# Half-array matmuls, late sums and row-wise scaling in a four-stage convolution kernel

## The chip, the cores and the metric

The kernel runs on one NeuronCore of a Trainium2 chip. The metric is the device time of one execution in microseconds. Three timed executions of the kernel before gave 6993.24, 6999.34 and 6999.97 us; the median is 6999.34 us.

## The reference

The input is a float32 batch of 8 images with 128 channels and 64 x 64 pixels. Four layers follow each other, each behind a normalisation and with a residual; the change touches the first two.

Layer 0 splits the channels. The upper 64 go through a 3 x 3 convolution. The lower 64 go through a state-space block, token by token over the 4096 pixels of an image:

```
t  = (x_id @ expand_w) @ concat_w + concat_b
xs, z = split(layernorm(t) @ in_w + in_b)
xc = silu(conv1d(xs, 3 taps));   dt, B, C = project(xc)
h  = exp(dt * A) * h + dt * B * xc        # 16 states per channel
y  = (sum over the 16 states of h * C + xc * D) * silu(z)
out = relu(t + y @ out_w + out_b)
```

Layer 1 normalises its input per group and then sweeps over the image in four directions. In each sweep a line is updated from the line before it: `new = cur + relu(conv1d(prev, w))`, with 9 taps and 128 x 128 channels. Layers 2 and 3 (two convolutions with a gate, and a deformable convolution) are not touched.

## The kernel before, in words

The program runs three stages one after the other: L0 (`layer0`), L1 (`layer1`, with `group_norm_scales` ahead of it) and L2 (`layers2_and_3`). All engines wait for each other between stages.

**L0.** Each image is cut into 8 chunks of 512 tokens, 64 chunks in all. A chunk has 16 steps, n = 0 to 15, one for each state. Each engine runs an instruction stream written by hand, in which `chunk` issues the work of step n and the tables `PE_AT`, `ACT_AT`, `POOL_AT`, `CONV_AT`, `SUM_AT` and `LATE_SUM_AT` say which other parts ride in which step. Semaphores alone couple the engines. In a step:

- PE (TensorE) broadcasts a row of B into PSUM tile `pB`, four slots, three steps ahead (`spread_B`, L841, an FP32R matmul), then adds weighted states into `pY` with an identity matmul (`sum_state`, L830, FP32), then does other FP32 matmuls of 128 x 512: three taps of the 1-D convolution (L570), the gate input (L576), two projections (L579, L583), centring (L559) and variance (L563) of a chunk two ahead, and the 3 x 3 convolution as `direct` (L847), three `pairs` (L850) and two `low` taps (L852). `project_out` (L835) finishes a chunk.
- DVE (VectorE) multiplies `pB` by dt*x (`product`, L963) and scans one state (L973). Once per chunk, in `gated` (L955), it multiplies the finished `pY` of the previous chunk by silu(z); it waits for that chunk's last sum.
- POOL (GpSimd) multiplies a state by C (`weigh`, L935) into an eight-slot ring, and does seven other elementwise operations per chunk, among them `result` (L940), which adds the residual, and the path to dt (L685 to L697).
- ACT (ScalarE) computes the decays (L896), activations and normalisations; `direct_term` (L884) preloads `pY` for the next chunk after `gated`.

States 0 to 13 of a chunk are summed in its own steps 4 to 15, states 14 and 15 in steps 0 and 1 of the next chunk. `gated` stands after scan 2, `project_out` in step 3, `result` on ACT in step 4 and on POOL in step 6. SP (SyncE) issues the DMAs in order; the results go to a scratch tensor in HBM.

**From L0 to L1.** The large tile `G.X` holds all 8 images, but in L0 six of its slots serve as rings for states and decays. Images 0 and 1 are read back from the scratch tensor during L0 (`KEEP = 2`). At its end SP issues `reload` of images 2 to 6, the last store, waits for all stores, and issues image 7. Only then does L1 begin.

**L1.** Eight images form two groups of four. ACT loads and splits the weights into a high and a low part (`split`; the low part on POOL, L190), normalises two images of each group whole (L215), DVE the other two (L259), and the sweeps begin. For each line and group, PE does 18 matmuls, DVE three operations (L265 to L269), ACT rounds the new line (`round_line`, L209) and DVE takes the rest (L252). The two groups alternate on PE. `split(1)` stands ahead of the first sweep's loop.

Of the kernel before, what the change touches and what calls it, by code (L numbers as in the profile page):

```python
# [23 lines left out]
P = 128  # L24
B, H, W = 8, 64, 64
HW = H * W
# [24 lines left out]
def host_constants():  # L51
# [6 lines left out]
    centre[:HALF, :HALF] = np.eye(HALF) - 1.0 / HALF  # L58
# [73 lines left out]
def layer1(nc, G, outer):  # L132
# [5 lines left out]
    NG, NI, PAD, LINES = 2, 4, 1, H - 1  # L138
    MID = TAPS // 2
    INSIDE = [(k, max(0, MID - k) // 2 * 2, W - max(0, k - MID) // 2 * 2) for k in (MID, *range(MID), *range(MID + 1, TAPS))]  # L140
    with ExitStack() as ctx:
# [15 lines left out]
        s_zero, s_edge = sem("p_zero"), sem("p_edges_zero")  # L157
        s_norm = [sem(f"p_S_normed{s}") for s in range(NG)]
# [17 lines left out]
        with nc.Block() as block:  # L176
            @block.sync
            def _(sp):
                sp.dma_start(raw[:], G.d[names[0]]).then_inc(s_raw, 16)
                weights2.load(sp)  # L180
                for d in range(1, 4):
                    sp.wait_ge(s_wlo, d)
                    sp.dma_start(raw[:], G.d[names[d]]).then_inc(s_raw, 16)
# [10 lines left out]
            def _(act):  # L194
# [11 lines left out]
                split(0)  # L206
# [3 lines left out]
                for d in range(4):  # L210
                    for s in range(NG):
                        if d == 0:
                            for b in (NI * s, NI * s + 1):
                                act.wait_ge(G.x_landed[b], 32)
                                act.activation(G.X[:, b, :], G.X[:, b, :], ACT.Identity, bias=G.shift[:, b:b + 1],  # L215
                                               scale=G.rstd[:, b:b + 1]).then_inc(s_norm[s], 1)
                            act.wait_ge(s_norm[s], NI)
                        else:
                            act.wait_ge(s_new[s], LINES * d)
                            act.wait_ge(s_lo[s], H * d)  # L220
# [28 lines left out]
            def _(dve):  # L249
# [4 lines left out]
                for d in range(4):  # L254
                    for s in range(NG):
                        if d == 0:
                            for b in (NI * s + 2, NI * s + 3):
                                dve.wait_ge(G.x_landed[b], 32)
                                dve.tensor_scalar(G.X[:, b, :], G.X[:, b, :], G.rstd[:, b:b + 1], G.shift[:, b:b + 1],  # L259
                                                  ALU.mult, ALU.add).then_inc(s_norm[s], 1)  # L260
# [65 lines left out]
def load_images_and_weights(nc, G, T, x_dram, clear):  # L326
# [4 lines left out]
    with ExitStack() as ctx:  # L331
# [18 lines left out]
        with nc.Block() as block:  # L350
# [13 lines left out]
            def _(sp):  # L364
# [4 lines left out]
                loads = [(expand[:], "expand_wT"), (concat[:], "concat_w"), (in_raw[0:HALF, :], "in_w"),  # L369
# [87 lines left out]
def layer0(nc, G, x_dram, x1_dram, c_dram):  # L457
# [7 lines left out]
    KEEP = 2  # L465
    with ExitStack() as ctx:
# [82 lines left out]
        CONV_AT = {9: 1, 11: 1, 12: 1, 13: 1, 14: 1, 15: 1}  # L549
# [1200 lines left out]
def lay_out(i):  # L1750

    def c(a):
        return np.ascontiguousarray(a)
# [48 lines left out]
```

## Time and profile before

| item | value |
|---|---|
| median of three runs | 6999.34 us |
| profiled execution, its own time | 6995.21 us |
| its span | 6993.1 us |
| PE busy | 6058.1 us (87%) |
| DVE busy | 5346.6 us (76%) |
| POOL busy | 4108.9 us (59%) |
| ACT busy | 3497.4 us (50%) |

L0 fills the span up to about 2140 us, L1 starts its matmuls at 2180 us, and the last stage the part from about 3800 us on. The busy shares are means over stages with different limits, so each stage has to be read by itself. The device time is 2.1 us longer than the span, and the median of the runs is 4.1 us above the profiled execution.

### The profile page before, as it was taken

The page shows a single profiled execution, that of the slowest core. Times are in us where ns is not written, and L with a number is a line of the kernel's source. Part 1 is how long each engine was busy: PE and PEld are TensorE (multiplying, and loading weights), DVE is VectorE, ACT ScalarE, POOL GpSimd, SP SyncE. Part 2 cuts the span into 40 slices and gives each one's busy share as a digit, 9 for nine tenths or more (in the row PEclk, how much of TensorE's full clock was granted, in tenths as well). Part 3 has the DMA queues.
Part 4 walks back from the last instruction along what each step waited for, and adds up shares of the span by engine and source line. Part 5 has one row for each costly group of instructions (what it writes and reads, how often), then busy time and mean ns, then how long its engine had stood idle before and what let it go on. Part 6 is the DMA issues. An engine that isn't in the chain of part 4 may idle for free. (4 is left out here: it accounts for less than half of the span.)

```text
span 6993.1 us, 95468 instructions
## 1 busy us (share of the span) xinstructions
PE 6058.1 (87%) x20859; PEld 3296.4 (47%) x20859; DVE 5346.6 (76%) x12727; ACT 3497.4 (50%) x6735; POOL 4108.9 (59%) x3869
## 2 busy tenths in 40 slices
PE   5999999999997999999998987888888878787663
PEld 2444444444445888888886332323232323232221
DVE  6999999999994555566666478787878878787767
ACT  4878887878883111122221255555545555555444
POOL 4999999989892000010000177777777777777773
PEclk9999999999998999999999999999898989899755
DMA  5454444444442000000001478787878787878778
GB/s 193 169 181 179 169 166 169 167 168 171 165 172 99 0 3 0 0 0 0 0 0 55 130 235 252 230 257 220 265 215 272 209 272 216 272 218 256 221 210 291
DMA packets 426207, 1131.00 MB, mean 162 GB/s; under 512 B 62372, under 2 KB 194802, under 8 KB 385394
## 3 DMA queue, kind: packets, MB, share of 16 engines
q0 software_dynamic: 187200, 629.56, 30.2%
q1 hardware_dynamic: 238520, 496.79, 20.6%
q14 instruction: 406, 3.33, 0.2%
q8 instruction: 81, 1.33, 0.1%
HBM read 997.65 MB, written 128.46 MB: 161 GB/s over the span
## 5 line engine op out<-in xcount | busy, mean ns | idle before, releaser
L1236 POOL DMA_INDIRECT d_ring<-corner_table,d_idx_now x2304 | 2211.5, 960 | 870.1 <-issue 718.5
L1283 ACT ACTIVATE d_mix<-d_ring,d_w_now 128x128 f32<-128x128 f32 x2304 | 888.9, 398 | 1258.5 <-DMA d_ring<-corner_table,d_idx_now 1154.9
L935 POOL TENSOR_TENSOR X<-X 128x512 f32<-128x512 f32 x1024 | 1288.3, 1274 | 181.7 <-DVE X L973 177.1
L243 PE MATMUL prop_ps<-prop_parts,prop_w_hi 128*128 128x496 f32 (+2 forms) x4536 | 1145.6, 397 | 0.0
L1430 PE MATMUL d_ps_s<-small,d_mix 128*128 128x128 f32 x2304 | 593.4, 337 | 630.4 <-DVE d_mix L1608 620.5
L973 DVE TENSOR_TENSOR_SCAN X<-X,m_pB 128x512 f32<-128x512 f32 x896 | 1132.6, 1269 | 0.0
L1608 DVE SCALAR_TENSOR_TENSOR d_acc<-d_ring,d_w_now,d_mix 128x128 f32<-128x128 f32 x2304 | 759.9, 356 | 408.1 <-ACT d_mix L1283 391.4
L830 PE MATMUL m_pY<-X,small 128*128 128x512 f32 x2048 | 1030.7, 600 | 30.6 <-POOL X L935 28.3
L209 ACT ACTIVATE prop_parts<-X 128x256 fp32r (+1 forms) x512 | 276.6, 541 | 1337.4 <-DVE X L269 1336.9
L1430 PEld LDWEIGHTS d_ps_s<-small,d_mix 128*128 128x128 f32 x2304 | 318.6, 149 | 1260.2 <-DVE d_mix L1608 856.1
L243 PEld LDWEIGHTS prop_ps<-prop_parts,prop_w_hi 128*128 128x128 f32 x4536 | 820.4, 189 | 162.6
L841 PE MATMUL m_pB<-m_bcs,m_pick 128*128 128x512 f32 x1027 | 816.5, 796 | 0.0
L963 DVE TENSOR_TENSOR m_pB<-m_dtx,m_pB 128x512 f32<-128x512 f32 x1024 | 694.3, 679 | 126.1 <-PE m_pB L841 107.1
L896 ACT ACTIVATE X<-m_dtv,m_A 128x512 f32<-128x512 f32 x1027 | 688.7, 713 | 102.2 <-POOL m_dtv L692 81.5
L1369 PE MATMUL d_ps_out<-d_samp,d_dcn_w 128*128 128x512 f32 x1152 | 725.1, 717 | 0.0
L1608 DVE SCALAR_TENSOR_TENSOR d_acc<-d_ring,d_w_now,d_acc 128x128 f32<-128x128 f32 x2304 | 698.8, 348 | 7.9 <-issue 7.9
L1608 DVE SCALAR_TENSOR_TENSOR d_mix<-d_ring,d_w_now,d_acc 128x128 f32<-128x128 f32 x2304 | 689.1, 340 | 0.0
L238 PE MATMUL prop_ps<-prop_parts,prop_w_lo 128*128 128x248 f32 (+2 forms) x4536 | 629.2, 283 | 26.0 <-ACT prop_parts L209 26.0
L238 PEld LDWEIGHTS prop_ps<-prop_parts,prop_w_lo 128*128 128x128 f32 x4536 | 617.6, 189 | 71.4 <-ACT prop_parts L209 29.0
L1420 PE MATMUL l_ps_a<-d_xn,d_off_w 128*27 128x512 f32 x1152 | 597.5, 642 | 5.4 <-ACT d_om L1341 5.4
L830 PEld LDWEIGHTS m_pY<-X,small 128*128 128x128 f32 x2048 | 373.6, 189 | 414.0 <-issue 214.8
L252 DVE TENSOR_TENSOR prop_parts<-X,prop_parts 128x256 fp32r<-128x256 f32 x512 | 267.4, 522 | 366.1 <-ACT prop_parts L209 365.9
(231 smaller groups left out, 7136.7 us busy)
## 6 DMA issues: line engine op xcount, KB each, us to landing
X<-c_scratch SPq DMA_DIRECT2D x256, 1024.0 KB, 4.9
corner_table<-d_tT SPq DMA_DIRECT2D x512, 128.0 KB
d_ring<-corner_table,d_idx_now POOLq DMA_INDIRECT x2304, 3.8
X<-in_x SPq DMA_DIRECT2D x8, 2048.0 KB, 15.6
m_res<-in_x SPq DMA_DIRECT2D x64, 256.0 KB, 4.5
x_scratch<-m_res SPq DMA_DIRECT2D x64, 256.0 KB, 2.0
X<-x_scratch SPq DMA_DIRECT2D x8, 2048.0 KB, 10.5
x_scratch<-X SPq DMA_DIRECT2D x8, 2048.0 KB, 8.8
```

The source lines that it names most:

```text
L238: pe.matmul(ps[s][:, 1, :, a:b], w_lo[:, d % 2, k * P:(k + 1) * P], hi[s][:, :, PAD + a + k - MID:PAD + b + k - MID], start=(k == MID), st ...
L243: mm = pe.matmul(ps[s][:, :, :, a:b], w_hi[:, d % 2, k * P:(k + 1) * P], parts[s][:, :, :, PAD + a + k - MID:PAD + b + k - MID], start=Fal ...
L830: pe.matmul(pY[:], G.ident, hc[:, n % NHC, :], start=False, stop=(n == NS - 1), skip_group_check=True).then_inc(s.sum, 1)
L841: pe.matmul(pB[:, n % NB, :], T.pick[:, n:n + 1].to_broadcast([P, P]), bcs[:, par, :], start=True, stop=True).then_inc(s.B, 1)
L935: pool.tensor_tensor(hc[:, n % NHC, :], h[:, n, :], Cb[:, n, :], ALU.mult).then_inc(s.HC, 1)
L963: dve.tensor_tensor(pB[:, n % NB, :], dtx[:, c % 2, :], pB[:, n % NB, :], ALU.mult).then_inc(s.U, 1)
L973: dve.tensor_tensor_scan(h[:, n, :], dA[:, n % NDA, :], pB[:, n % NB, :], T.zero[:, 0:1] if c == 0 else h[:, n, CH - 1:CH], ALU.mult, ALU. ...
L1236: pool.indirect_dma_start(out=ring[:, m % RING, :], out_offset=None, in_=flat, in_offset=bass.IndirectOffsetOnAxis(ap=idx_now[:, c % 2, m: ...
L1283: act.activation(R[:, k % 3, t, :], ring[:, m % RING, 0:P], ACT.Copy, scale=w_now[:, c % 2, 4 * m:4 * m + 1]).then_inc(s_r0, 1)
L1369: pe.matmul(ps_out[:], dcn_w[:, k, :], samp[:, k % 3, :], start=(k == 0), stop=(k == TAPS - 1)).then_inc(s_dcn, 1)
L1430: pe.transpose(ps_s[k % 3][:, t, :], R[:, k % 3, t, :], G.ident).then_inc(s_turn, 1)
L1608: dve.scalar_tensor_tensor(R[:, k % 3, t + j, :] if corner == 3 else acc[:, t + j, :], ring[:, m % RING, corner * P:(corner + 1) * P], w_n ...
```

## The change

The change has four parts.

1. Six matmuls per chunk of L0 contract over 64 rows instead of 128, and are brought into three adjacent couples of which one reads rows 0 to 63 and the other rows 64 to 127: `low` and centring, `low` and variance, the third 1-D tap and the gate input. To give the gate input its own rows, the centring matrix is duplicated into both halves of its columns, and the gate half of `in_w` is loaded into rows 64 to 127, with two more small DMAs at the start.
2. The sums of states 11, 12 and 13 move one step later, 13 to 15 are late sums in steps 0, 1, 2; `gated` stands after scan 3, `project_out` in step 4, `direct_term` in step 4 as before, `result` on ACT in step 5 and on POOL in step 8. The 3 x 3 taps take the steps 7, 8, 10, 11, 13, 15.
3. At the end of L0 only the first halves (32 of 64 rows) of images 2 and 3 are read back. L1 issues the first halves of images 4 to 7 behind its first weights, and then the second halves of images 2 to 7.
4. L1 no longer normalises whole images first. ACT normalises two rows of each image, and then, in the first sweep, row t + 1 ahead of rounding row t (four operations for each group). `split(1)` moves to the middle of that sweep, behind a wait for the second halves.

```diff
+    for half in (0, HALF):
+        centre[:HALF, half:half + HALF] = np.eye(HALF) - 1.0 / HALF
...
 (layer1, SP)
                 sp.dma_start(raw[:], G.d[names[0]]).then_inc(s_raw, 16)
+                for b in range(NI, B):
+                    sp.dma_start(G.X[:, b, 0:HALFWAY * W], x1_dram[:, b * HW:b * HW + HALFWAY * W]).then_inc(G.x_landed[b], 16)
+                for b in range(G.KEEP, B):
+                    sp.dma_start(G.X[:, b, HALFWAY * W:HW], x1_dram[:, b * HW + HALFWAY * W:(b + 1) * HW]).then_inc(s_late, 16)
...
 (layer1, ACT)
+                def normalise(s, first, n):
+                    for b in range(NI * s, NI * s + NI):
+                        x = XV[:, b, bass.ds(first, n), :].rearrange("p h w -> p (h w)")
+                        act.activation(x, x, ACT.Identity, bias=G.shift[:, b:b + 1],
+                                       scale=G.rstd[:, b:b + 1]).then_inc(s_norm[s], 1)
+                def first_sweep():
                     for s in range(NG):
+                        for b in range(NI * s, NI * s + NI):
+                            act.wait_ge(G.x_landed[b], 32)
+                        normalise(s, 0, 2)
+                        act.wait_ge(s_norm[s], NI)
+                        round_line(0, 0, s)
+                        if s == 0:
+                            split(0)
+                    for first, last in ((1, HALFWAY - 1), (HALFWAY - 1, LINES)):
+                        if first > 1:
+                            act.wait_ge(s_late, 16 * (B - G.KEEP))
+                            split(1)
+                        with act.Fori(first, last) as t:
+                            for s in range(NG):
+                                normalise(s, t + 1, 1)
+                                act.wait_ge(s_new[s], t)
+                                round_line(0, t, s)
...
 (layer1, DVE)
-                            for b in (NI * s + 2, NI * s + 3):
-                                dve.wait_ge(G.x_landed[b], 32)
-                                dve.tensor_scalar(G.X[:, b, :], G.X[:, b, :], G.rstd[:, b:b + 1], G.shift[:, b:b + 1],
...
 (layer0)
-        CONV_AT = {9: 1, 11: 1, 12: 1, 13: 1, 14: 1, 15: 1}
+        CONV_AT = {7: 1, 8: 1, 10: 1, 11: 1, 13: 1, 15: 1}
-        LATE_SUM_AT = {0: 14, 1: 15}
+        LATE_SUM_AT = {0: 13, 1: 14, 2: 15}
...
-                pe.matmul(pf[0][:], T.centred[:], xnc[:, c % 4, :], start=True, stop=True).then_inc(s.p1, 1)
+                pe.matmul(pf[0][:], T.centred[0:HALF, :], xnc[0:HALF, c % 4, :], start=True, stop=True).then_inc(s.p1, 1)
-                pe.matmul(pf[1][:], G.mean64, sq[:], start=True, stop=True).then_inc(s.var, 1)
+                pe.matmul(pf[1][:], G.mean64[0:HALF, :], sq[0:HALF, :], start=True, stop=True).then_inc(s.var, 1)
-                mm = pe.matmul(pf[0][:], T.scan_in[:, j, :], un[:, par, j:j + CH], start=(j == 0), stop=(j == 2))
+                rows = slice(0, HALF if j == 2 else P)
+                mm = pe.matmul(pf[0][:], T.scan_in[rows, j, :], un[rows, par, j:j + CH], start=(j == 0), stop=(j == 2))
-                pe.matmul(pf[1][:], T.inz[:], un[:, par, 2:2 + CH], start=True, stop=True).then_inc(s.z, 1)
+                pe.matmul(pf[1][:], T.inz[HALF:P, :], un[HALF:P, par, 2:2 + CH], start=True, stop=True).then_inc(s.z, 1)
...
-                for b in range(KEEP, B - 1):
-                    reload(b)
+                for b in range(KEEP, G.NI):
+                    sp.dma_start(G.X[:, b, 0:HW // 2], x1_dram[:, b * HW:b * HW + HW // 2]).then_inc(G.x_landed[b], 16)
                 store(G_LAST, (NCH - 1) % 2)
                 sp.wait_ge(s.stored, 16 * B * NCH)
-                reload(B - 1)
...
+                    for k in range(2):
+                        yield pe.matmul(out, T.low[HALF:P, k, :], xn[HALF:P, c % 2, 2:2 + ROWS, 2 * k:2 * k + W],
+                                        start=False, stop=False)
                     for k in range(3):
                         yield pe.matmul(out, T.pairs[:, k, :], xn[:, c % 2, 0:ROWS, k:k + W], start=False, stop=False)
-                    for k in range(2):
-                        yield pe.matmul(out, T.low[:, k, :], xn[:, c % 2, 2:2 + ROWS, 2 * k:2 * k + W], start=False, stop=False)
...
 (POOL)
-                        if prev and n == 6:
+                        if prev and n == 8:
                             result(*prev)
 (DVE)
-                        if prev and n == 2:
+                        if prev and n == 3:
                             gated(*prev[0::2])
```

Line numbers differ between the two kernels: `spread_B` is L841 before and L864 now, `sum_state` L830 and L853. On PE, steps 8 to 10 of a chunk in L0 before (`m_pf0` and `m_pf1` are the two scratch banks of PSUM):

```order
L841 MATMUL m_pB<-m_bcs,m_pick 128x512
L830 MATMUL m_pY<-X,small 128x512
L559 MATMUL m_pf0<-m_xnc,m_centred 128x512
L841 MATMUL m_pB<-m_bcs,m_pick 128x512
L830 MATMUL m_pY<-X,small 128x512
L847 MATMUL m_pO<-m_xnc,m_direct 128x512
L841 MATMUL m_pB<-m_bcs,m_pick 128x512
L830 MATMUL m_pY<-X,small 128x512
L563 MATMUL m_pf1<-m_sq,small 128x512
```

and the same steps now:

```order
L864 MATMUL m_pB<-m_bcs,m_pick 128x512
L853 MATMUL m_pY<-X,small 128x512
L873 MATMUL m_pO<-m_xn,m_low 128x512
L582 MATMUL m_pf0<-m_xnc,m_centred 128x512
L864 MATMUL m_pB<-m_bcs,m_pick 128x512
L853 MATMUL m_pY<-X,small 128x512
L864 MATMUL m_pB<-m_bcs,m_pick 128x512
L853 MATMUL m_pY<-X,small 128x512
L873 MATMUL m_pO<-m_xn,m_low 128x512
L586 MATMUL m_pf1<-m_sq,small 128x512
```

Before, each step holds one broadcast and two other matmuls. Now steps 8 and 10 hold three, of which the last two are a couple of half-array matmuls, and step 9 holds one.

On PE, from the sum of state 12 to that of state 15, before (steps 14 to 1):

```order
L830 MATMUL m_pY<-X,small 128x512
L852 MATMUL m_pO<-m_xn,m_low 128x512
L841 MATMUL m_pB<-m_bcs,m_pick 128x512
L830 MATMUL m_pY<-X,small 128x512
L852 MATMUL m_pO<-m_xn,m_low 128x512
L841 MATMUL m_pB<-m_bcs,m_pick 128x512
L830 MATMUL m_pY<-X,small 128x512
L570 MATMUL m_pf0<-m_un,m_scan_in 128x512
L841 MATMUL m_pB<-m_bcs,m_pick 128x512
L830 MATMUL m_pY<-X,small 128x512
```

and now (steps 15 to 2):

```order
L853 MATMUL m_pY<-X,small 128x512
L876 MATMUL m_pO<-m_xn,m_pairs 128x512
L864 MATMUL m_pB<-m_bcs,m_pick 128x512
L853 MATMUL m_pY<-X,small 128x512
L594 MATMUL m_pf0<-m_un,m_scan_in 128x512
L864 MATMUL m_pB<-m_bcs,m_pick 128x512
L853 MATMUL m_pY<-X,small 128x512
L594 MATMUL m_pf0<-m_un,m_scan_in 128x512
L864 MATMUL m_pB<-m_bcs,m_pick 128x512
L853 MATMUL m_pY<-X,small 128x512
```

The stretch has the same ten matmuls in number and kind, and stands one step later.

On SP, from the end of L0 (the last chunk's final DMAs) into L1, before:

```order
L774 DMA X<-x_scratch 128x4096 x5
L759 DMA x_scratch<-m_res 128x512
L774 DMA X<-x_scratch 128x4096
L728 UNCONDITIONAL_BRANCH
L177 UNCONDITIONAL_BRANCH
L179 DMA prop_raw<-in_w_down 128x1152
L293 DMA l_w<-in_l_w 128x640
```

and now:

```order
L840 DMA X<-x_scratch 128x2048 x2
L783 DMA x_scratch<-m_res 128x512
L752 UNCONDITIONAL_BRANCH
L180 UNCONDITIONAL_BRANCH
L182 DMA prop_raw<-in_w_down 128x1152
L184 DMA X<-x_scratch 128x2048 x4
L186 DMA X<-x_scratch 128x2048 x6
L316 DMA l_w<-in_l_w 128x640
```

Five whole images stood ahead of the last store; now two halves do, and ten halves follow the first weights in L1.

## Rows read from the trace of the kernel before

**Rows 1.** Busy time in L0 and in L1: PE, PEld, DVE, ACT, POOL, clock, DMA.

```profile
103.00:2127.00 2024.00, 1982.81 (x4979) 928.41 (x4978) 1882.06 (x2111) 1631.85 (x2679) 1826.64 (x1469) 1.00 0.48 170
2192.00:3810.00 1618.00, 1601.47 (x9040) 1394.79 (x9038) 979.33 (x2019) 277.92 (x512) 30.16 (x39) 1.00 0.00 1
```

**Rows 2.** Waits in L0 (100 to 2127 us): total us, times, longest us.

```profile
PE m_pY L830 <- POOL X L935: 28.3, 115, 0.3
DVE m_sz L955 <- PE m_pY L830: 53.7, 59, 1.0
```

**Rows 3.** The 64 executions of `gated`: min/median/max ns, first and last start.

```profile
L955 DVE TENSOR_TENSOR m_sz<-m_pY,m_sz x64: 664/691/693, 140.8 to 2134.1; 128x512 f32<-128x512 f32 x64
```

**Rows 4.** Timeline of POOL, one chunk of L0: start us, us, engine, line.

```profile
1002.54 1.27 POOL L935 TENSOR_TENSOR X<-X 128x512 f32<-128x512 f32 x1 [0.50 <-DVE X L973]
...
1017.93 2.50 POOL L935 TENSOR_TENSOR X<-X 128x512 f32<-128x512 f32 x2
...
1034.21 1.27 POOL L935 TENSOR_TENSOR X<-X 128x512 f32<-128x512 f32 x1 [0.49 <-DVE X L973]
```

**Rows 5.** Timeline of PE, the same chunk.

```profile
1019.25 1.13 PE L830 MATMUL m_pY<-X,small 128*128 128x512 f32 x2 [0.25 <-POOL X L935]
...
1020.67 0.80 PE L841 MATMUL m_pB<-m_bcs,m_pick 128*128 128x512 f32 x1
...
1027.15 1.02 PE L570 MATMUL m_pf<-m_un,m_scan_in 128*128 128x512 f32 x2
1028.01 1.02 PE L576 MATMUL m_pf<-m_un,m_inz 128*128 128x512 f32 x2
1028.47 0.79 PE L841 MATMUL m_pB<-m_bcs,m_pick 128*128 128x512 f32 x1
...
1029.56 0.79 PE L841 MATMUL m_pB<-m_bcs,m_pick 128*128 128x512 f32 x1
```

**Rows 6.** Timeline of DVE, the same chunk.

```profile
1015.27 2.44 DVE L973 TENSOR_TENSOR_SCAN X<-X,m_pB 128x512 f32<-128x512 f32 x2
...
1021.51 0.70 DVE L963 TENSOR_TENSOR m_pB<-m_dtx,m_pB 128x512 f32<-128x512 f32 x1 [0.59 <-PE m_pB L841]
...
1026.27 0.69 DVE L955 TENSOR_TENSOR m_sz<-m_pY,m_sz 128x512 f32<-128x512 f32 x1 [0.93 <-PE m_pY L830]
...
1027.47 1.27 DVE L973 TENSOR_TENSOR_SCAN X<-X,m_pB 128x512 f32<-128x512 f32 x1
...
1029.24 1.27 DVE L973 TENSOR_TENSOR_SCAN X<-X,m_pB 128x512 f32<-128x512 f32 x1
```

**Rows 7.** Timeline of PE in L2, where the array's tile changes (rows*columns).

```profile
5000.89 1.02 PE L1369 MATMUL d_ps_out<-d_samp,d_dcn_w 128*128 128x512 f32 x2
5001.84 1.90 PE L1420 MATMUL l_ps_a<-d_xn,d_off_w 128*27 128x512 f32 x4
5003.68 0.59 PE L1430 MATMUL d_ps_s<-small,d_mix 128*128 128x128 f32 x2
```

**Rows 8.** Timeline of the handover from L0 to L1.

```profile
2134.14 2.41 SPq L774 DMA_DIRECT2D X<-x_scratch  x5
...
2138.16 0.34 SPq L759 DMA_DIRECT2D x_scratch<-m_res  x1
...
2161.75 0.34 SPq L774 DMA_DIRECT2D X<-x_scratch  x1
...
2166.23 0.34 SPq L179 DMA_DIRECT2D prop_raw<-in_w_down  x1
...
2187.98 1.52 PE L238 MATMUL prop_ps<-prop_parts,prop_w_lo 128*128 128x256 f32 x9 [2.03 <-ACT prop_parts L209]
```

**Rows 9.** Timeline of L1: a DVE row at its start, an ACT row within.

```profile
2189.32 2.65 DVE L269 SCALAR_TENSOR_TENSOR X<-prop_sum,X 128x256 f32 x1
...
2401.22 0.42 ACT L209 ACTIVATE prop_parts<-X 128x256 fp32r x1 [2.77 <-DVE X L269]
```

**Rows 10.** Timeline of SP at the start of the program, one small load.

```profile
4.15 0.59 SPq L376 DMA_DIRECT2D w_in_raw<-in_in_w  x1
```

More of the change, by code:

```diff
@@ L129, in _, with layer1 @@
                 nc.scalar.activation(mv[:, :, 0], mean[:, 1, :], ACT.Sqrt, bias=G.eps5[:, 0:1]).then_inc(s_std, 1)
-def layer1(nc, G, outer):
-    NG, NI, PAD, LINES = 2, 4, 1, H - 1
+def layer1(nc, G, outer, x1_dram):
+    NG, NI, PAD, LINES = 2, G.NI, 1, H - 1
+    HALFWAY = H // 2
     MID = TAPS // 2
@@ L205, in split @@
                     act.activation(w_hi[:, d % 2, :], raw[:], ACT.Copy).then_inc(s_whi, 1)
-                split(0)
                 def round_line(d, t, s):
                     act.activation(hi[s][:, :, PAD:PAD + W], line(d, s, t), ACT.Copy).then_inc(s_hi[s], 1)
-                for d in range(4):
-                    for s in range(NG):
[L212 to L220, printed above, removed]
+                def normalise(s, first, n):
[3 more added lines that the diff above has]
+                                       scale=G.rstd[:, b:b + 1]).then_inc(s_norm[s], 1)
@@ new lines, in first_sweep @@
+                def first_sweep():
+                    for s in range(NG):
+                        for b in range(NI * s, NI * s + NI):
[14 more added lines that the diff above has]
+                                round_line(0, t, s)
+                    for s in range(NG):
+                        act.wait_ge(s_new[s], LINES)
+                        round_line(0, LINES, s)
@@ L221, in _ @@
+                first_sweep()
+                for d in range(1, 4):
+                    for s in range(NG):
+                        act.wait_ge(s_new[s], LINES * d)
+                        act.wait_ge(s_lo[s], H * d)
                         round_line(d, 0, s)
@@ L368, in _ @@
                 sp.wait_ge(s_zero, 13)
-                loads = [(expand[:], "expand_wT"), (concat[:], "concat_w"), (in_raw[0:HALF, :], "in_w"),
+                loads = [(expand[:], "expand_wT"), (concat[:], "concat_w"), (in_raw[0:HALF, :], "in_w"), (in_raw[HALF:P, P:2 * P], "in_w_gate"), (ln_g[HALF:P, :], "ln_g"),
                          (concat_b[0:HALF, :], "concat_b"), (ln_g[0:HALF, :], "ln_g"), (ln_b[0:HALF, :], "ln_b"),
@@ L464, in layer0 @@
     LEAD = 3
-    KEEP = 2
+    KEEP = G.KEEP
     with ExitStack() as ctx:
@@ L862, in chunk @@
                             sum_state(g - 1, LATE_SUM_AT[n])
-                        if prev and n == 3:
+                        if prev and n == 4:
                             project_out(g - 1, c - 1)
@@ L913, in chunk @@
                             decay(g + 1, n + LEAD - NS, 1 - c % 2)
-                        if n == 3:
+                        if n == 4:
                             direct_term(g, c)
-                        if prev and n == 4:
+                        if prev and n == 5:
                             result(*prev)
@@ L1740, in build_program @@
         G.gn_done = 0
+        G.KEEP, G.NI = 2, 4
         G.x_landed = [ctx.enter_context(nc.semaphore(f"x_landed{b}")) for b in range(B)]
-        for n, stage in (("L0", lambda: layer0(nc, G, d["x"], x1, c_rows)), ("L1", lambda: layer1(nc, G, ctx)),
+        for n, stage in (("L0", lambda: layer0(nc, G, d["x"], x1, c_rows)), ("L1", lambda: layer1(nc, G, ctx, x1)),
                          ("L2", lambda: layers2_and_3(nc, G, x1, x3, out))):
```

8 lines of the change are left out of this document (3 added, 5 removed).

## The prediction

> **What bounds the kernel now.** I read the busy times by stage first, then the waits of the first stage, then the timelines of one of its chunks, engine by engine, and last the timeline between the stages. The change touches L0, L1 and what lies between; L2 is left as it is.
>
> In L0, PE is busy for 1983 of 2024 us, but DVE has 1882 and POOL 1827 [rows 1]. With three engines within 8% of each other, a busy share doesn't name the bound. The waits do: PE waits 115 times for POOL's weighted state ahead of a sum, and DVE waits 59 times, up to 1.0 us, for PE's last sum ahead of `gated` [rows 2]. The sums themselves wait little, yet these are links of one loop. `gated` runs 64 times from 140.8 to 2134.1 us [rows 3], so a chunk takes 1993.3 / 63 = 31.64 us.
>
> The loop (A) can be followed in one chunk. POOL waits for the scan of state 6 and starts `weigh` at 1002.54; from there it runs without a wait on another engine until `weigh` of state 12 is done, the first of the two at 1017.93 [rows 4]. PE's sum of state 12 waits for that and starts at 1019.25 [rows 5]: 16.71 us. PE then does ten matmuls in a row, to the sum of state 15, and `gated` starts at 1026.27 behind it [rows 6]: 7.02 us. DVE goes on with `gated`, a product, scans 3 to 6, and POOL's next `weigh` of state 6 starts at 1034.21 [rows 4]: 7.94 us. Together 31.67 us, the chunk's whole time.
>
> Between the stages the last store, issued at 2138.16, stands behind five image reloads in the DMA queue; SP passes the wait for it only at 2161.75. L1's first instructions follow at 2166.23, and the first matmul of the second group at 2187.98 [rows 8]. From then on PE is busy for 1601 of 1618 us [rows 1], so L1's sweeps end when PE's work ends, and an earlier start is passed on in full.
>
> **The sums one step later.** The ten matmuls from sum 12 to sum 15 stay the same, 7.02 us. `gated` stands behind scan 3, so the loop now closes over scans 4 to 7 and `weigh` of state 7; these are four scans again, 7.94 us. `result` goes from ahead of `weigh` 7 to behind `weigh` 8, so it stays inside POOL's stretch, but the stretch begins with `weigh` 7 and loses `weigh` 6. One POOL operation in a row takes about 1.24 us (two in 2.50) [rows 4]. Loop A becomes 16.71 - 1.24 + 7.02 + 7.94 = 30.43 us, 1.24 less per chunk. SP issues the broadcasts of C behind the store that `result` releases, so they come later by some 4 us (two steps of 1.77 and one POOL operation); POOL reaches `weigh` 0 of the next chunk only behind the rows at 1017.93, 15 us after `weigh` 6 [rows 4]. That hides it, and I cost it at nothing; without that cover it would be those 4 us per chunk.
>
> **The couples on PE.** What is late next is a second loop (B). A step's broadcast of B needs the scan of the step before it, and feeds a product three steps ahead. Before, every step held 0.23 + 2 x 0.86 us of PE work, except one (0.86 from L570 to L576, and 1.09 for a step with a broadcast and one FP32 matmul [rows 5]). Now the work is lumped: step 5 holds four FP32 matmuls, step 3 none. From step 5, which needs scan 4, to the broadcast in step 12 PE does seven broadcasts, 14 whole FP32 matmuls and two couples: 7 x 0.23 + 14 x 0.86 + 2x = 13.65 + 2x, x being a couple's time. From a broadcast's start to its product is 0.84 (1020.67 to 1021.51), product and scan take 0.60 + 1.27 [rows 5, 6], so scan 14 ends 2.71 later. DVE then needs 1.17 for scan 15 (2.44 for two), 2 x 0.60 + 1.27 for two products and scan 0, and three scans at 1.77 (1027.47 to 1029.24), 0.60 for `gated`, and scan 4 at 1.77 [rows 6]: 11.32. Loop B is 13.65 + 2x + 2.71 + 11.32 + 0.05 for a semaphore (1017.93 + 1.27 to 1019.25 [rows 4, 5]) = 27.73 + 2x.
>
> No couple exists in the trace, so x is bounded. Fully beside each other it is 0.86, one matmul; in a row without overlap it is 1.72 plus two changes of the tile. Such a change is seen in L2: L1369's two records of 0.43 end their stream at 5001.75, L1420 with another tile starts at 5001.84, its four records should end at 5003.56 and L1430 starts at 5003.68 [rows 7]. That is 0.09 to 0.12. A weight load that isn't hidden adds 0.1 (a sum of 1.13 instead of 1.02 [rows 5]), most of it on top, so 0.18 a change, and the upper end by these rows is 2.08 (a dearer change is the third rival). An FP32 matmul is two records, and all rows of PE start in program order. Then only the second record of the first matmul and the first of the second can lie beside each other: 3 x 0.43 + 2 x 0.18 = 1.65. I take that. Loop B is 31.03 us (29.45 and 31.89 at the ends), so it, not A, sets the chunk.
>
> The Trainium skill ("TensorE: Matmul & The Clock Gate", Packing small matmuls, The mechanism) states that matmuls are strictly first in, first out, and that only different row groups overlap; by that rule a couple saves one record of two passes, as taken above. The Trainium skill ("TensorEngine Tiling (Array Packing)", Tiling Modes) also says that changing the mode drains TensorE, which speaks against couples spread over a chunk; the 0.09 to 0.12 us above agree in kind.
>
> L0 gains 31.64 - 31.03 = 0.61 us for each of 63 chunks: 38 us. Its bounds are 31.64 - 30.43 = 1.21 (76 us) and -0.25 (-16 us).
>
> **The handover.** Ahead of the last store stand 2.1 MB instead of 10.5. The old queue moved 10.75 MB in 27.6 us (2134.14 to 2161.75) [rows 8], 0.39 MB/us. 2.36 MB take 6.1, so the store lands some 2 to 3 us after its issue, at about 2141: 20.7 us earlier. L1's block begins at 2145.5. The second group needs the first weights (0.59 MB) and four half images (4.2 MB): 12.3 us, to 2157.8. Four scalings of two rows and a rounding cost at most 5 x 0.42, the row of L209 with twice the elements [rows 9]: 2159.9 against 2187.98. That is 28 us. The second weights are now subtracted on POOL in the sweep: at the start such a subtraction held a DVE operation for 2.65 instead of 0.42 [rows 9], so up to 2.2 come back; I take 1. Net 27, bounds 20 (only the earlier store) and 29.
>
> **Row scaling in the sweep.** ACT waits 2.77 us for DVE ahead of each rounding [rows 9]. Four scalings of 64 elements cost at most 4 x 0.42 = 1.7 there, so nothing. Without that cover each microsecond too many costs 2 x 62 us. The wait for the second halves stands in the middle of the sweep, with the second split and the rounding behind it. They are issued some 200 us before, so it holds nothing.
>
> **Two more loads at the start** cost SP 0.59 us each [rows 10], ahead of the wait that releases the weights: 1.2 us, not hidden, at least 0.
>
> **Sum.** 6995.2 - 38 - 27 + 1.2 = 6931.4 for an execution like the profiled one. The median of the runs is 4.1 above that one: 6935.5, rounded to 6935.
>
> **The rivals.**
> 1. The halves don't overlap. For it: the trace has no two matmuls side by side. x = 2.08, B = 31.89, L0 loses 16: 6999.3 - 27 + 1.2 + 16 = 6990.
> 2. The halves lie fully beside each other, or the changes of tile are hidden by the weight loads. x is at most 1.3, B at most 30.3, and loop A sets 30.43: -76, 6897. Against it: the order of records above. The Trainium skill ("TensorEngine Tiling (Array Packing)", Theoretical Speedup) names up to 2x for 64 rows.
> 3. Slower: six changes of tile per chunk each empty PE, and the next matmul starts as after an idle time. L1430 with 128 columns, a quarter of 512, would stream in 0.86 / 4 = 0.21, but takes 0.59 behind such a change [rows 7]; were the other 0.38 paid beside the 0.12, a change costs 0.50, and without overlap x = 1.72 + 1.00 = 2.72. B = 33.17, L0 loses 96: 7069. It decides from x = 2.16 on, where the loss in L0 eats the handover's gain. Against it: the 0.59 holds the end of the last record's pipeline, as every row does.
> 4. L0 gains as forecast, but the scalings don't fit ACT's idle time, 0.4 us too much for each of 124 roundings, +50: 6985. Against it: 1.7 of 2.77 us.
>
> **How the numbers follow.** Forecast 0.60, rivals 0.12, 0.17, 0.06, 0.05. The likeliest's own range (x from 1.45 to 1.85, handover 20 to 29) is 6905 to 6970. Eight in ten need the second rival and the lower part of the first: 6892 to 6985. A measurement of this kernel tells 0.2%, 14 us, from no change, so faster is below 6985: the forecast, rival 2 and part of 1 and 4, 0.85. Same 0.08, slower 0.07.
>
> **What would show it.** Starts of `gated` 31.0 us apart; PE's waits for POOL ahead of sums nearly gone, DVE waiting for `pB` in steps 11 to 15; couples of 1.65 us, the second's first record beginning with the first's second. The last store passed at 2141 less L0's gain, and the second group's first matmul 19 us behind it. Rounding rows in the first sweep every 3.2 us as before (0.42 + 2.77 [rows 9]). The prediction is wrong where chunks stay at 31.6 us with couples above 2 us, or where PE in the first sweep waits for ACT.

## The result and the profile after

The changed kernel is slower. Its median is 7144.6 us (7137.78 to 7149.93, 8 runs) against 6997.8 us (6993.24 to 7003.69, 8 runs) for the kernel before, a ratio of 1.021 with a 95% interval of 1.0199 to 1.0221. The forecast was 6935 us.

A correction comes first. The section on the change says that `direct_term` stands "in step 4 as before". That is wrong: the change moves it on ACT from step 3 to step 4 (the edit of e1 below, read backwards). So on ACT it went from ahead of the table load and the silus (parts of a step follow its own work) to behind them. These are ACT's rows around it in a chunk, without the rows of X and of the result that follow, before:

```
L884 ACTIVATE m_pY<-m_xc,m_D 128x512
L641 ACT_TABLE_LOAD
L641 ACTIVATE m_xc<-m_pf,m_scan_b 128x512
L644 ACTIVATE m_sz<-m_pf,m_in_b 128x512
L645 ACT_TABLE_LOAD
L896 ACTIVATE X<-m_dtv,m_A 128x512
```

and now:

```
L665 ACT_TABLE_LOAD
L665 ACTIVATE m_xc<-m_pf,m_scan_b 128x512
L668 ACTIVATE m_sz<-m_pf,m_in_b 128x512
L669 ACT_TABLE_LOAD
L920 ACTIVATE X<-m_dtv,m_A 128x512
L908 ACTIVATE m_pY<-m_xc,m_D 128x512
```

The loss lies in L0. First the busy times of the stretch shown in [rows 1] (PE, PEld for its weight loads, DVE, ACT, POOL, then the clock granted to TensorE as a share of 2.4 GHz, DMA share, GB/s), after:

```profile
103.00:2127.00 2024.00, 1841.11 (x4588) 795.74 (x4589) 1739.77 (x1944) 1500.19 (x2461) 1679.30 (x1352) 0.96 0.44 157
```

Every engine is less busy than in [rows 1], so a new wait slows them all, and PE's granted clock is 0.96 instead of 1.00. The 64 executions of `gated`, as in [rows 3], give the chunk:

```profile
L979 DVE TENSOR_TENSOR m_sz<-m_pY,m_sz x64: 659/692/693, 144.2 to 2307.4; 128x512 f32<-128x512 f32 x64
```

(2307.4 - 144.2) / 63 = 34.33 us, against 31.64. That is 2.69 us in each of 63 chunks, 170 us in L0. The waits of L0 (total us, times, longest us) name where the time goes:

```profile
DVE m_pB L987 <- PE m_pB L864: 288.8, 188, 40.8
POOL m_bcs L704 <- ACT m_bcf L684: 221.8, 59, 5.9
PE m_pY L853 <- ACT m_pY L908: 119.9, 59, 3.1
```

The kernel before has the first of these waits too, but shorter, and none like the other two:

```profile
DVE m_pB L963 <- PE m_pB L841: 107.1, 127, 39.5
```

PE now waits 59 times, 2.0 us on average, for `direct_term` ahead of the sum of state 0. One chunk shows how it comes about. The timeline of DVE, with `gated` and a later product:

```profile
1003.81 0.69 DVE L979 TENSOR_TENSOR m_sz<-m_pY,m_sz 128x512 f32<-128x512 f32 x1 [0.44 <-PE m_pY L853]
...
1014.53 0.70 DVE L987 TENSOR_TENSOR m_pB<-m_dtx,m_pB 128x512 f32<-128x512 f32 x1 [2.93 <-PE m_pB L864]
```

of ACT:

```profile
1004.86 0.69 ACT L665 ACTIVATE m_xc<-m_pf,m_scan_b 128x512 f32<-128x512 f32 x1 [2.89 <-PE m_pf L594]
1005.45 0.68 ACT L668 ACTIVATE m_sz<-m_pf,m_in_b 128x512 f32<-128x512 f32 x1
1006.15 1.28 ACT L669 ACT_TABLE_LOAD   x1
1007.44 0.72 ACT L920 ACTIVATE X<-m_dtv,m_A 128x512 f32<-128x512 f32 x1
1008.07 0.67 ACT L908 ACTIVATE m_pY<-m_xc,m_D 128x512 f32<-128x512 f32 x1
```

of PE (the couple of third tap and gate input, a broadcast, and the first sums of the next chunk):

```profile
1003.70 0.69 PE L594 MATMUL m_pf<-m_un,m_scan_in 64*128 64x512 f32 x1
1003.71 0.69 PE L600 MATMUL m_pf<-m_un,m_inz 64*128 64x512 f32 x1
1004.24 0.59 PE L594 MATMUL m_pf<-m_un,m_scan_in 64*128 64x512 f32 x1
1004.24 0.59 PE L600 MATMUL m_pf<-m_un,m_inz 64*128 64x512 f32 x1
1004.76 0.72 PE L864 MATMUL m_pB<-m_bcs,m_pick 128*128 128x512 f32 x2
...
1006.34 0.49 PE L864 MATMUL m_pB<-m_bcs,m_pick 128*128 128x512 f32 x1
1008.89 3.25 PE L853 MATMUL m_pY<-X,small 128*128 128x512 f32 x4 [2.06 <-ACT m_pY L908]
1011.93 1.47 PE L603 MATMUL m_pf<-m_xc,m_bc 128*128 128x512 f32 x2
```

and the granted clock (before the DMA share) in two stretches of this chunk, the busy times ahead of it in the order of [rows 1]:

```profile
1008.90:1013.20 4.30, 4.30 (x6) 1.79 (x7) 2.69 (x3) 1.68 (x3) 3.12 (x3) 0.60 0.02 6
1014.00:1030.00 16.00, 16.00 (x45) 7.06 (x43) 14.01 (x16) 13.84 (x25) 12.56 (x11) 1.00 0.39 151
```

`gated` frees `pY` at 1004.50. ACT could write the direct term 0.1 us later, but issues it at 1008.07, behind two silus, 1.28 us of table load and a decay. PE stands idle for 2.06 us, and then two sums take 3.25 us. In the kernel before, PE's timeline has the same four records without a wait, at the high level:

```profile
1030.18 1.88 PE L830 MATMUL m_pY<-X,small 128*128 128x512 f32 x4
```

Behind the idle time TensorE was granted 1.2 GHz for most of 4.3 us, and 2.4 GHz again from 1014 on. The projections of B, C and dt come later with the sums, so ACT, POOL and DVE wait in their turn; the wait for the broadcast in DVE's row and POOL's 221.8 us are the same delay again.

The trace also separates wait and clock. Of the 63 intervals from the first sum of a chunk to that of the next, 11 begin with a pair of sums under 2.2 us and last 32.6 us on average; 52 begin with a pair of 2.7 us or more and last 34.7 us. The waits ahead of the pairs are 1.9 and 2.1 us on average. So the low level costs some 1.8 us where it occurs, in 52 of 63 chunks.

Between the stages it went nearly as forecast. The rows that answer to [rows 8], SP's and PE's timelines:

```profile
2311.55 0.34 SPq L783 DMA_DIRECT2D x_scratch<-m_res  x1
2319.44 0.34 SPq L182 DMA_DIRECT2D prop_raw<-in_w_down  x1
...
2335.50 0.74 PE L266 MATMUL prop_ps<-prop_parts,prop_w_lo 128*128 128x256 f32 x4 [3.42 <-ACT prop_parts L215]
```

From the last `gated` to the second group's first matmul it is 28.05 us instead of 53.90. In the sweep, ACT scales and rounds as follows (compare [rows 9]):

```profile
2499.87 1.44 ACT L220 ACTIVATE X<-X,shift,rstd  x4
2502.70 0.42 ACT L215 ACTIVATE prop_parts<-X 128x256 fp32r x1 [1.40 <-DVE X L292]
2503.03 1.42 ACT L220 ACTIVATE X<-X,shift,rstd  x4
2505.88 0.42 ACT L215 ACTIVATE prop_parts<-X 128x256 fp32r x1 [1.43 <-DVE X L292]
```

Four scalings take 1.4 us, ACT still waits 1.4 us for DVE, and a line of a group takes 3.18 us as before.

### The profile page after: what moved, and what is told of

It is laid out like the page before. It is cut to its first block and busy times, and to the rows that moved or that the text cites. A ratio compares the mean times of both kernels' runs of the same rounds, so it can differ in the third digit from the quotient of the medians.

```text
span 7150.1 us, 96402 instructions
## 1 busy us (share of the span) xinstructions
PE 6076.8 (85%) x20859; PEld 3227.5 (45%) x20859; DVE 5340.4 (75%) x12723; ACT 3648.1 (51%) x7235; POOL 4119.9 (58%) x3869
## 5 line engine op out<-in xcount | busy, mean ns | idle before, releaser
L853 PE MATMUL m_pY<-X,small 128*128 128x512 f32 x2048 | 1097.6, 636 | 184.2 <-ACT m_pY L908 130.4
L864 PE MATMUL m_pB<-m_bcs,m_pick 128*128 128x512 f32 x1027 | 704.2, 695 | 13.9 <-DVE X L997 13.8
L853 PEld LDWEIGHTS m_pY<-X,small 128*128 128x128 f32 x2048 | 392.8, 197 | 521.9 <-issue 335.3
```

Source lines behind the costliest of these rows:

```text
L853: pe.matmul(pY[:], G.ident, hc[:, n % NHC, :], start=False, stop=(n == NS - 1), skip_group_check=True).then_inc(s.sum, 1)
L864: pe.matmul(pB[:, n % NB, :], T.pick[:, n:n + 1].to_broadcast([P, P]), bcs[:, par, :], start=True, stop=True).then_inc(s.B, 1)
```

## The experiments

Theory: the later `direct_term` alone makes the changed kernel slow; without it the change would gain. Rival: TensorE's couples, or the later gate, cost more than they save. All ratios are to the kernel before, run on the same chip (medians 6996.2, 6999.8 and 6997.5 us in the three groups of four); the interval is 95%.

| run | chunk, us | median, us | ratio (interval) |
|---|---|---|---|
| changed kernel | 34.33 | 7144.6 | 1.0210 (1.0199 to 1.0221) |
| e1 direct term in step 3 | 31.96 | 6987.6 | 0.9986 (0.9976 to 0.9995) |
| e2 handover and row scaling alone | 31.65 | 6972.4 | 0.9966 (0.9952 to 0.9980) |
| e3 changed, 128-row matmuls | 34.04 | 7114.7 | 1.0168 (1.0152 to 1.0185) |
| e4 changed, old places in L0 | 31.47 | 6958.6 | 0.9946 (0.9930 to 0.9963) |
| e5 direct term ahead of the exp table | 30.96 | 6933.2 | 0.9911 (0.9895 to 0.9928) |
| e6 e1, silu table loaded earlier | 30.71 | 6911.0 | 0.9879 (0.9862 to 0.9895) |
| e7 e4, silu table loaded earlier | 31.42 | 6956.6 | 0.9944 (0.9928 to 0.9961) |
| e8 e4, result one and two steps later | 32.10 | 6999.5 | 1.0001 (0.9991 to 1.0010) |
| e9 e6, 128-row matmuls | 31.03 | 6936.1 | 0.9909 (0.9893 to 0.9926) |
| e10 e6, GpSimd's result in step 6 | 30.33 | 6890.7 | 0.9847 (0.9831 to 0.9864) |
| e11 e6, GpSimd's result in step 5 | 30.27 | 6887.3 | 0.9843 (0.9827 to 0.9859) |
| e12 before, direct term in step 4 | 34.31 | 7173.3 | 1.0253 (1.0236 to 1.0270) |

The chunk is always the span between the first and the last `gated`, over 63: a mean. Where a median is named below, it is that of the 63 distances between successive `gated`; in the kernel before it is 31.65 us.

### e1: the direct term back in step 3

```diff
-                        if n == 4:
+                        if n == 3:
                             direct_term(g, c)
```

> The changed kernel with one step moved back: direct_term stands on ACT in step 3 again, ahead of silu, instead of in step 4 behind it. Theory 1 (direct_term is queued behind silu, which waits for PE's third tap and brings a table load, so that PE's first sum waits and its clock falls): chunks of L0 go from 34.3 us to between 30.4 (loop A) and 31.0, 63 times 3.3 to 3.9 us, so 6897 to 6937 us. Theory 2 (the couples and the lumped order on PE cost the time): the chunk keeps most of it, 33 us or more, 7060 us or more. Theory 3 (result, later on POOL, holds up the broadcasts of C or dt): the chunk stays above 32.5, 7030 us or more.

This one line takes back 157 us: theory 1 holds for the direction, and the kernel is just faster than before. But 6987.6 misses the 6897 to 6937 that theory 1 named. ACT's and POOL's timelines show another wait in its place:

```profile
1000.12 0.69 ACT L908 ACTIVATE m_pY<-m_xc,m_D 128x512 f32<-128x512 f32 x1 [3.87 <-DVE m_sz L979]
1000.84 1.28 ACT L665 ACT_TABLE_LOAD   x1
1002.13 0.69 ACT L665 ACTIVATE m_xc<-m_pf,m_scan_b 128x512 f32<-128x512 f32 x1
...
1009.27 0.59 ACT L684 ACTIVATE m_bcf<-m_pf 80x512 f32<-80x512 f32 x1
```

```profile
1009.94 1.27 POOL L704 TENSOR_TENSOR m_bcs<-m_bcf,m_bcs 32x512 fp32r<-32x512 f32 x1 [1.31 <-ACT m_bcf L684]
```

ACT waits 3.87 us for `gated`, and only then loads the silu table, takes the silus, loads the exp table and so on up to the rounding of B and C. POOL waits 1.31 us for that, and starts its long stretch late. The loop is now `gated` (999.40), B and C rounded (10.46 later), POOL's stretch, the last sums, `gated`.

### e2: handover and row scaling alone

The kernel before with parts 3 and 4 of the change, L0 untouched but for the reloads at its end:

```diff
-                for b in range(KEEP, B - 1):
-                    reload(b)
+                for b in range(KEEP, G.NI):
+                    sp.dma_start(G.X[:, b, 0:HW // 2], ...)
...
+                                normalise(s, t + 1, 1)
```

> The kernel before with the third and fourth part of the change alone: half images read back at the end of L0, scaling row by row in L1. All theories: L0 as before, 31.6 us per chunk; the stretch from the last gated to the second group's first matmul falls from 53.9 to 28 us, and the first sweep keeps 3.18 us per line and group: 26 us less, 6972 us. A rival within this part (the scalings or the second split disturb the sweep) would give 6985 us or more.

6972.4 us, 24 less than before, in a chunk of 31.65 us: the forecast of 27 within 3.

### e3: the changed order with matmuls on 128 rows

```diff
-                rows = slice(0, HALF if j == 2 else P)
+                rows = slice(0, P)
...
-                pe.matmul(pf[1][:], T.inz[HALF:P, :], un[HALF:P, par, 2:2 + CH], ...)
+                pe.matmul(pf[1][:], T.inz[:], un[:, par, 2:2 + CH], ...)
```

and the same for centring, variance and `low`; the two added loads are left out.

> The changed kernel with its order kept, but the six half-array matmuls of a chunk contract over all 128 rows again (and without the two additional loads). Theory 1: the wait of PE for direct_term stays, and PE does about 0.66 us more for each of three couples, two of them on the stretch from step 5 to 12: chunks of 34.3 to 36.3 us, 7145 to 7270 us. Theory 2: without couples the cost goes: 31.6 us, 6975 us.

7114.7 us: still 1.7% slower than before, so the couples aren't the cause of the loss. It is even 30 us faster than the changed kernel, which neither theory said. The wait for the direct term is shorter (100.8 us from 145 to 2120 us, against 118.5). The larger part is the clock: here 25 of the 63 intervals between first sums begin with a pair under 2.2 us, against 11 in the changed kernel. Interval by interval e3 is not faster: 32.8 us behind such a pair and 34.8 us behind the others, against 32.6 and 34.7. Why the low level comes less often here isn't shown.

### e4: couples in the old order

The changed kernel with the old tables and steps of the sums, `gated`, `project_out`, `direct_term` and both results:

```diff
-        LATE_SUM_AT = {0: 13, 1: 14, 2: 15}
+        LATE_SUM_AT = {0: 14, 1: 15}
...
-                        if prev and n == 3:
+                        if prev and n == 2:
                             gated(*prev[0::2])
```

> The changed kernel with the couples and the new places of the 3 x 3 taps, but the sums, gated, project_out, direct_term and result at their places of before. Theory 1: PE has three times 0.66 us less to do, and one tap fewer lies between sum 12 and sum 15, so loop A falls by 0.86 to 30.8 us: 6999 - 53 - 26 = 6920 us (6890 to 6950). Theory 2: as slow as the changed kernel, 7100 us or more. Theory 3: between 6920 and 6975.

6958.6 us, 14 below e2 and above theory 1's range, so theory 3. The couples and the new tap places give 0.18 us per chunk here. In this order `gated` still waits for the last sum (82 us in all), and PE for POOL. One tap fewer lies between sums 12 and 15, but now the sum of state 14 waits for its weighed state:

```profile
1018.06 1.13 PE L854 MATMUL m_pY<-X,small 128*128 128x512 f32 x2 [0.24 <-POOL X L960]
```

Only a tap and sum 15 follow before `gated` (1021.17), so POOL's stretch, which the couples don't shorten, sets this order. The first `gated` starts at 140.8 us, exactly as in [rows 3], and at 140.0 us in e2, which lacks the two added loads: they cost less than 1 us.

### e5: the direct term behind the silus, ahead of the exp table

```diff
-                        if n == 4:
-                            direct_term(g, c)
...
                         parts_ahead(n)
+                        if n == 3:
+                            direct_term(g, c)
+                            act.preload_act_table_set("natural_log_exp_and_others")
```

(the same preload is taken out of the silu part).

> The changed kernel with the direct term issued right behind the two silu activations, ahead of the exp table load and of the decay that stood before it. Theory 1 (the direct term's place on ScalarE alone makes the changed kernel slow, because sum 0 on TensorE waits 2.06 us behind 1.28 of table load and one decay, and TensorE then runs at its low level): the wait of sum 0 goes, TensorE stays at the high level, the chunk comes to about 30.9 us instead of 34.33, time 6900 to 6935 us. Rival (any place behind the silus is late, since the silus wait for the taps of step 2): sum 0 still waits 1 us or more, the chunk is 32 to 34 us, time 7000 to 7120 us.

6933.2 us, 3.37 us per chunk less than the changed kernel, although the direct term still stands behind the silus. PE's waits for it shrink from 118.5 us to 3.7 (from 145 to 2120 us). So it is the table load and the decay ahead of it, 1.9 us in the timeline above, that made the loss, with the lower clock that followed.

### e6: the silu table ahead of the direct term

```diff
                         if n == 3:
+                            act.preload_act_table_set("silu_and_others")
                             direct_term(g, c)
```

on top of e1.

> The changed kernel with the direct term back in step 3 and the silu table loaded ahead of it, in the 3.87 us in which ScalarE is idle there. Theory 1 (with the direct term in step 3 the chunk of 31.96 us is set by a chain on ScalarE: gated result, direct term, table load, two silus, table load, B and C, and GpSimd waits 1.31 us at its end): the 1.28 us of table load leaves the chain, the chunk is about 30.7 us, time 6900 to 6915 us, and GpSimd's wait for the rounded B and C nearly goes. Rival (GpSimd's weighed states bound it whatever ScalarE does): 6980 to 6990 us, as with the direct term in step 3 alone.

6911.0 us and 30.71 us per chunk, as theory 1 has it. ACT's timeline:

```profile
1025.73 1.28 ACT L939 ACT_TABLE_LOAD   x1
1029.57 0.69 ACT L908 ACTIVATE m_pY<-m_xc,m_D 128x512 f32<-128x512 f32 x1 [2.56 <-DVE m_sz L980]
1030.20 0.67 ACT L665 ACTIVATE m_xc<-m_pf,m_scan_b 128x512 f32<-128x512 f32 x1
```

The load lies in ACT's idle time, and the silu follows the direct term at once. POOL's waits for the rounded B and C (100 to 2127 us) fall from 82.4 us in e1 to 3.1. So the table load on ACT's way is what e1 loses against this run, 77 us.

With ACT out of the way, the prediction's loop A can be followed (`weigh` of state 7, sum 12, `gated`, `weigh` of state 7):

```profile
1006.37 1.28 POOL L960 TENSOR_TENSOR X<-X 128x512 f32<-128x512 f32 x1 [0.49 <-DVE X L998]
1021.84 1.12 PE L853 MATMUL m_pY<-X,small 128*128 128x512 f32 x2 [0.95 <-POOL X L960]
1028.85 0.69 DVE L980 TENSOR_TENSOR m_sz<-m_pY,m_sz 128x512 f32<-128x512 f32 x1 [0.47 <-PE m_pY L853]
1036.79 1.28 POOL L960 TENSOR_TENSOR X<-X 128x512 f32<-128x512 f32 x1 [0.50 <-DVE X L998]
```

The links are 15.47, 7.01 and 7.94 us, 30.42 together; the prediction had 15.47, 7.02 and 7.94. The median is 30.43 us. The mean is higher because at six of the seven changes of image the distance is 33.1 to 33.6 us (31.9 in the kernel before). What holds these chunks isn't shown.

### e7: the same table load in the old order

The edit of e6 on top of e4.

> The matmul couples with the old places of the sums, gate and result, and the silu table loaded ahead of the direct term. Theory 1: here GpSimd never waits for the rounded B and C, so that the 0.6 to 1.3 us that they come earlier are worth nothing: 6950 to 6965 us, as without the earlier load (6958.6). Rival (the chain on ScalarE bounds this order as well): 6900 to 6935 us.

6956.6 us, no change against e4, as theory 1 said. With the old gate, POOL finds B and C rounded in time; only the later gate puts ACT's chain on the loop.

### e8: the finished result later, in the old order

```diff
-                        if prev and n == 4:
+                        if prev and n == 5:
                             result(*prev)
...
-                        if prev and n == 6:
+                        if prev and n == 8:
                             result(*prev)
```

(first ACT, then POOL), on top of e4.

> The direct term in step 3 and the sums, the output projection and the gated result in their old steps, but the finished result one step later on ScalarE and two later on GpSimd, as in the changed kernel. Theory 1 (the later gate, not the later result, delays the chain on ScalarE): 6950 to 6970 us, as with everything in its old step (6958.6). Rival (the later result delays GpSimd's weighed states): 6980 to 7000 us, as with the direct term in step 3 alone (6987.6).

6999.5 us: the rival holds. POOL's timeline:

```profile
1015.91 1.27 POOL L960 TENSOR_TENSOR X<-X 128x512 f32<-128x512 f32 x1 [0.49 <-DVE X L998]
1017.32 1.27 POOL L705 TENSOR_TENSOR m_bcs<-m_bcf,m_bcs 32x512 fp32r<-32x512 f32 x1
1018.84 1.27 POOL L960 TENSOR_TENSOR X<-X 128x512 f32<-128x512 f32 x1 [0.25 <-POOL m_bcs L705]
1020.07 1.28 POOL L965 TENSOR_TENSOR m_res<-m_res,m_fin 128x512 f32<-128x512 f32 x1
```

Before the rest of B and C POOL waits 0.5 us for DVE in each step; behind it POOL waits for no other engine until the last weighed state. In step 6 the result filled such a gap; in step 8 it lies in the busy stretch. The loss is 0.63 us per chunk, 41 us. Loop A gives the same for this edit alone: the stretch begins with `weigh` 7, so it loses one operation (1.24 us) but closes over one more scan (1.77 us), 0.53 us in all; the medians are 31.44 us in e4 and 31.98 us here. The later gate takes that scan out again. From e8 to e1 (sums, gate and output projection one step later) the time falls by 12 us only, as ACT's way then sets the chunk; the rest comes with e6.

### e9: e6 with matmuls on 128 rows

The edit of e3 on top of e6.

> The changed kernel with the direct term in step 3, the silu table loaded ahead of it, and all 64-row matmuls of the first stage back on 128 rows (without the two added loads). Theory 1 (once ScalarE's chain is out of the way, the way from sum 12 to sum 15 is on the loop, and the third tap and the gate input as a couple of 1.06 us instead of 1.72 us are worth their full 0.66 us there): the chunk grows from 30.71 to about 31.4 us, time 6945 to 6960 us. Rival (the couples only fill time in which TensorE waits anyway): 6905 to 6915 us, as with the couples (6911.0).

6936.1 us, between the two. The couples are worth 25 us here, 0.32 us per chunk, half of the 0.66 that theory 1 put on the loop. From 1000 to 1030.75 us PE is busy for 30.66 us and shows no wait, so PE's own work seems to set the chunk here (median 30.75 us), not loop A.

### e10 and e11: GpSimd's result earlier

```diff
-                        if prev and n == 8:
+                        if prev and n == 6:
                             result(*prev)
```

on top of e6 (POOL only), and with 5 in place of 6.

> The changed kernel with the direct term in step 3, the silu table loaded ahead of it, and the finished result on GpSimd in step 6 instead of 8, ahead of the rest of B and C. Theory 1 (GpSimd is busy without a gap from the rest of B and C to the last weighed state, with the result in this stretch, while 0.5 us gaps stand ahead of it): the stretch begins about 0.6 us later and is 1.23 us shorter, the chunk is about 30.1 us, time 6865 to 6885 us. Rival (the result's place on GpSimd does not matter, the place on ScalarE does): 6905 to 6915 us.

> As the run with the result in step 6 on GpSimd, but in step 5. Theory 1: the result begins as soon as ScalarE has finished it (0.3 us into GpSimd's first gap), two gaps of 0.5 us take it up, the stretch is 1.0 us earlier at its end, the chunk about 29.7 us, time 6840 to 6870 us. Rival (GpSimd waits for ScalarE's result in step 5, and the gap only moves): 6880 to 6915 us.

6890.7 and 6887.3 us. Both gain against e6, so the place on POOL counts, but less than theory 1 named (6865 to 6885 and 6840 to 6870); between the two there is no clear difference. With step 6, loop A closes over one scan less again: 30.43 - 0.53 = 29.90 us, and e10's median is 29.89. The miss lies at the six changes of image, 34.3 to 34.8 us each. With step 5, the time falls into the rival's range. POOL waits for ACT's result 64 times, 24.8 us in all, which is 0.4 us a chunk; the DVE row of `gated` shows what else is over:

```profile
1017.09 0.67 DVE L980 TENSOR_TENSOR m_sz<-m_pY,m_sz 128x512 f32<-128x512 f32 x1
...
1028.56 0.70 DVE L988 TENSOR_TENSOR m_pB<-m_dtx,m_pB 128x512 f32<-128x512 f32 x1 [0.17 <-PE m_pB L864]
...
1030.90 0.70 DVE L988 TENSOR_TENSOR m_pB<-m_dtx,m_pB 128x512 f32<-128x512 f32 x1 [0.47 <-PE m_pB L864]
```

`gated` doesn't wait any more, so POOL's loop no longer sets the chunk; DVE's remaining waits are for PE's broadcasts. That this is the prediction's loop B (27.73 + 2 x 1.06 = 29.85 us for a median of 29.83) is argued, not tested; with 1.72 in place of 1.06 the same sum gives 31.17 us for e9, above its 30.75. e11 beats both kernels: 1.6% below the kernel before.

### e12: the direct term alone

The kernel before with one edit:

```diff
-                        if n == 3:
+                        if n == 4:
                             direct_term(g, c)
```

> The kernel before with one edit: the direct term in step 4 instead of 3, as the change has it. Theory 1 (this move by itself makes the loss: the direct term comes behind the silus, the exp table load and a decay, some 6 us later, and sum 0, here still in step 4, waits about 3 us for it, after which TensorE runs at its low level for some matmuls): the chunk grows from 31.64 to 34 to 36 us, time 7150 to 7280 us. Rival (the loss needs the later gate as well, and the old order has slack for it): 6990 to 7060 us.

7173.3 us, 2.5% slower. Sum 0 waits as in the changed kernel, 59 times for 130.5 us (row of PE's waits in L0):

```profile
PE m_pY L830 <- ACT m_pY L884: 130.5, 59, 3.2
```

So the move needs neither couples nor a later gate to do its damage.

## Why the prediction was wrong, point by point

The runs give a ledger of medians: before 6997.8, handover and row scaling 6972.4 (-25), couples and new tap places 6958.6 (-14), later result 6999.5 (+41), later sums, gate and output projection 6987.6 (-12), later direct term 7144.6 (+157). The runs come from different chips, on which the kernel before differs by less than 4 us, and what a step is worth depends on the steps ahead of it.

- **The step that failed.** The prediction gave `direct_term` no term at all, as it took its step for unchanged; so it had no wait of PE for ACT, and no lower clock behind it. Its move costs 157 us in the changed order (e1) and 176 in the old one (e12). Without this move the kernel takes 6988 us, 0.1% below the kernel before and still just outside the range, so it isn't the only miss.
- **The sums one step later.** Loop A was to be 30.43 us, and so it is, link by link, in e6. But the sum left out ACT: the later `gated` delays direct term, silus and rounding of B and C, and POOL's stretch no longer starts as soon as it could. That was 1.25 us per chunk (e1 against e6), and it is the second miss. The longer chunks at the changes of image weren't foreseen either.
- **The later result** was in loop A: POOL's stretch loses a weighed state and keeps the result. By itself it costs 41 us (e8), which the later gate was to pay back. What the prediction didn't say is that the result could have stayed in step 6, which is 20 us faster (e10 against e6). That the later broadcasts of C cost nothing has no run of its own.
- **The couples.** x was to be 1.65 us; in the timeline above it is 1.06 (1003.70 to 1004.76). The second rival was right on this, and its argument against, that records start in program order, was wrong: the gate input's first record starts 0.01 us behind the tap's first, ahead of the tap's second at 1004.24. With 1.06 loop B is 29.85 us, below loop A, which then sets the chunk as that rival has it (6897; e6 takes 6911.0). The couples by themselves are worth 14 us with the new tap places (e4) and 25 us (e9). The Trainium skill ("TensorE: Matmul & The Clock Gate", Packing small matmuls, The mechanism) lets matmuls run strictly first in, first out. In the rows this holds for the two matmuls as wholes, but not for their records, which interleave; the prediction had put the order on the records, and the rows decide. The Trainium skill ("TensorEngine Tiling (Array Packing)", Theoretical Speedup) names up to 2x for 64 rows; here 1.72 / 1.06 = 1.6 was measured.
- **The handover** was right: 25.85 us of the 27 forecast in the trace, 24 in e2.
- **Row scaling** was right: it hides in ACT's idle time, with 1.4 us left.
- **Two more loads** were to cost 1.2 us; they cost less than 1 us (e4 against e2). The changed kernel's first `gated` is 3.4 us late by the direct term, as e12, without these loads, has it at 144.2 us as well.
- **The slower rival** put the loss on tile changes. Both changes of tile together can cost at most 0.2 us in a couple (1.06 against 0.86 for one whole matmul). The loss came from a wait for ACT, which no rival named.

## What to carry to other kernels

Read a diff of step numbers against the instruction order of every engine, not only of those that one expects to bind: an instruction that moves one step in a table can come to stand behind table loads and activations of its own queue, here 1.9 us, and PE pays for it with a wait in nearly every chunk. When a consumer is put later, follow what stands behind it in each queue, and use the idle time ahead of it for what needs no data, such as a table load. Put side work into the gaps of a paced engine, not into its busy stretch.

## What the runs showed of the hardware

- Two FP32 matmuls of 64 rows in the two halves of the array run side by side in both of their passes: 1.06 us for the couple, with the changes of tile, against 1.72 us for two of 128 rows.
- In the chunk shown, an idle time of 2.06 us of TensorE was followed by a granted clock of 0.60 over 4.3 us (1.2 GHz for most of it). The sums behind the wait ran long in 52 of 63 chunks, and the low level cost some 1.8 us there, nearly as much as the wait. Not every such wait was followed by it: in e12, with 2.2 us of wait on average, 44 of 63.
- How often the clock fell counted for more than the length of the matmuls ahead of the wait: e3, with matmuls on 128 rows and waits of 1.7 instead of 2.0 us, had the long sums in 38 of 63 chunks instead of 52, and was 30 us faster than the changed kernel.
